# Summing the softmax over heads by three contiguous additions instead of one strided reduction

### What is the reference?

```python
N, E = (512, 16384)
D_IN, D_OUT, H = (512, 512, 8)
...
scores = jnp.einsum('nhd,mhd->nhm', q, k) / np.sqrt(HEAD)
adj = jnp.zeros((N, N), jnp.float32).at[edge_index[0], edge_index[1]].set(1.0)
scores = jnp.where(adj[:, None, :] == 0, -1000000000.0, scores)
attn = jax.nn.softmax(scores, axis=1)
attn_out = jnp.einsum('nhm,mhd->nhd', attn, v).reshape(N, D_OUT)
attn_out = attn_out @ Wo + bo
h1 = _layer_norm(x + attn_out, g1, be1)
```

### Which lines change?

Where one `tensor_reduce` read the tile with the heads innermost, heads 0 to 3 are added to heads 4 to 7 (128 x 1024), the halves of that are added (128 x 512), and the last two (128 x 256) give the sum. The partial sums lie in a part of the tile `y` that is free at that time. The semaphore of the sum now counts three per step. The two waits that stood before the reduction stand before the last addition.

```diff
+        sums = y[:, 0:2, :].rearrange("p t (h n) -> p (t h) n", n=HALF)
...
-                eng.wait_ge(s["s_sum"], u + 1)
+                eng.wait_ge(s["s_sum"], 3 * u + 3)
...
             def sum_heads(u):
                 eng.wait_ge(s["s_exp"], u + 1)
+                need(eng, s["s_sum"], 3 * u)
+                eng.tensor_tensor(sums[:, :, :], S3[u % 3][:, 0:4, :], S3[u % 3][:, 4:8, :], ALU.add).then_inc(s["s_sum"], 1)
+                eng.wait_ge(s["s_sum"], 3 * u + 1)
+                eng.tensor_tensor(sums[:, 0:2, :], sums[:, 0:2, :], sums[:, 2:4, :], ALU.add).then_inc(s["s_sum"], 1)
+                eng.wait_ge(s["s_sum"], 3 * u + 2)
                 need(eng, s["att_ready"], u - 1)
                 need(eng, s["att_rest"], u - 1)
-                eng.tensor_reduce(ssm[:, u % 2, :], S3[u % 3].rearrange("p h n -> p n h"), AX.X, ALU.add).then_inc(s["s_sum"], 1)
+                eng.tensor_tensor(ssm[:, u % 2, :], sums[:, 0, :], sums[:, 1, :], ALU.add).then_inc(s["s_sum"], 1)
```

### What did one profiled run look like?

One profiled execution on the slowest core, in us unless ns is written; L12 is line 12 of the kernel. 1 busy time (PEld: TensorE's weight loads), 2 busy tenths in 40 slices (PEclk: granted clock), 3 DMA queues, 4 the chain that ended last, 5 costly groups with the idle time before them and its releaser, 6 DMA issues.

```text
span 886.8 us, 13493 instructions
## 1 busy us (share of the span) xinstructions
PE 794.2 (90%) x3767; PEld 595.8 (67%) x3768; DVE 633.6 (71%) x1094; ACT 431.2 (49%) x838; POOL 330.4 (37%) x314
## 2 busy tenths in 40 slices
PE   7949989778789995899999999999999998779993
PEld 5737867555334742788888888888888643747672
DVE  6897626999865640699999998989898326335557
ACT  2313221223225221687878788878887325432232
POOL 2270040333305004776565666666640004420122
PEclk9979989888999997699999999999999989579997
DMA  9321130500220086776565555555542000000001
GB/s 245 127 64 59 59 122 1 190 1 1 63 91 0 1 292 192 152 157 131 116 124 118 121 116 119 117 125 118 118 89 70 4 0 19 0 1 0 0 0 48
DMA packets 41672, 74.70 MB, mean 84 GB/s; under 512 B 12723, under 2 KB 17227, under 8 KB 41262
## 3 DMA queue, kind: packets, MB, share of 16 engines
q0 software_dynamic: 18352, 46.24, 23.7%
q1 hardware_dynamic: 23294, 28.13, 10.0%
HBM read 66.75 MB, written 7.60 MB: 84 GB/s over the span
## 4 chain that ended last, share of the span: by engine, by line
PE 75%; DVE 14%; issue 4%; ACT 3%; DMA 1%; POOL 1%; DVEq 0%; ACTq 0%; SPq 0%; POOLq 0%
PE banks L681 10%; PE banks L917 7%; PE banks L918 7%; PE banks L916 7%; PE banks L929 7%; PE banks L710 7%; PE banks L687 3%; PE banks L894 3%; PE banks L945 3%; PE banks L688 3%; PE banks L689 3%; PE banks L911 2%; DVE smx L1162 2%; PE banks L899 2%; PE banks L900 2%
## 5 line engine op out<-in xcount | busy, mean ns | idle before, releaser
L397 POOL DMA_INDIRECT WA<-dst_table,idx_now x68 | 115.3, 1696 | 23.4 <-issue 20.1
L917 PE MATMUL banks<-w_lo,h_hi 128*128 128x512 f32 x272 | 108.0, 397 | 0.0
L916 PE MATMUL banks<-w_hi,h_hi 128*128 128x512 f32 x272 | 107.9, 397 | 0.0
L918 PE MATMUL banks<-w_hi,h_lo 128*128 128x512 f32 x272 | 107.9, 397 | 0.0
L710 PE MATMUL banks<-oh_cnt,oh_src 128*128 128x512 f32 x272 | 80.6, 419 | 16.0 <-DVE oh_cnt L1091 16.0
L388 POOL DMA_INDIRECT WA<-src_table,idx_now x68 | 73.2, 1077 | 36.9 <-POOL idx_now L384 26.4
L929 PE MATMUL banks<-oh,mB 128*128 x600 | 74.2, 269 | 0.9 <-issue 0.9
L929 PEld LDWEIGHTS banks<-oh,mB 128*128 128x128 f32 x600 | 72.6, 191 | 2.1 <-issue 1.9
L1288 DVE SCALAR_TENSOR_TENSOR mB<-uB,banks 128x512 f32<-128x512 f32 x68 | 46.8, 688 | 26.1 <-ACT uB L592 25.7
L710 PEld LDWEIGHTS banks<-oh_cnt,oh_src 128*128 128x128 f32 x272 | 47.7, 196 | 26.1 <-issue 14.3
L590 ACT ACTIVATE uB<-uB 128x512 f32<-128x512 f32 x68 | 43.1, 633 | 40.8 <-DVE uB L1310 40.8
(11 more groups left out here) (245 smaller groups left out, 1947.2 us busy)
## 6 DMA issues: line engine op xcount, KB each, us to landing
WA<-in_L_gnn_W SPq DMA_DIRECT2D x6, 1024.0 KB, 7.1
eaT<-eaT_dram SPq DMA_DIRECT2D x34, 128.0 KB
WA<-in_L_gnn_W POOLq DMA_DIRECT2D x4, 1024.0 KB, 9.2
eaT_dram<-eaT_out SPq DMA_DIRECT2D x3, 1280.0 KB, 4.5
WA<-in_L_gnn_Ws SPq DMA_DIRECT2D x3, 1024.0 KB, 15.5
WA<-in_edge_attr SPq DMA_DIRECT2D x2, 768.0 KB, 10.2
WA<-src_table,idx_now POOLq DMA_INDIRECT x68, 3.5
WA<-dst_table,idx_now POOLq DMA_INDIRECT x68, 4.7
```

What stands on the lines that cost most here:

```text
L397: eng.indirect_dma_start(out=G[:, 2 * k + j, :], out_offset=None, in_=dst_table, in_offset=bass.IndirectOffsetOnAxis(ap=idx_now[:, k, 2 + ...
L916: eng.matmul(to, hi, w2_hi[:, c, :], start=False, stop=False)
L917: eng.matmul(to, hi, w2_lo[:, c, :], start=False, stop=False)
L918: mm = eng.matmul(to, lo, w2_hi[:, c, :], start=False, stop=(c == NT - 1))
```

### How fast was the old version?

| | |
|---|---|
| time, median of 3 runs | 883.74 us (883.23 to 885.55) |
| profiled execution's own time | 888.56 us |
| its span | 886.8 us |
| mean granted TensorE clock | 0.933 of full speed |
| busy: TensorE matmul / VectorE / ScalarE / GpSimd | 90% / 71% / 49% / 37% |
| chain that ended last: TensorE / VectorE | 75% / 14% of the span |
| first and last sum over heads start | 154.0 us and 228.0 us |

### What was predicted before the run?

VectorE was taken to set the pace in the 8 attention steps. The first saves 1.30 us, the second loses about 0.8 us, six lose 0.41 us each: about 2.0 us more, 885.7 us, range 882.5 to 888.0 us.

### Did it help?

About level: a run takes 0.44% more time than it did.

The changed kernel took 889.36 us (median of 12 runs, 884.23 to 892.36) against 884.42 us for the kernel before beside it (12 runs, 882.98 to 889.05). The ratio is 1.0044, which is that of the means (889.00 and 885.13 us), with a 95% interval of 1.0022 to 1.0065, that is 3.9 us slower (1.9 to 5.7); the medians lie 4.9 us apart. The profiled execution of the changed kernel took 886.29 us, with a span of 884.5 us and a mean granted TensorE clock of 0.939.

What follows compares the result with a forecast made beforehand.

Steps and rivals of the forecast that it cites:

- within 0.3%: Whole kernel time: chance 0.56 of staying within 0.3%, against 0.14 faster and 0.30 slower by more than that.
- the wait that was forecast: Attention step shown: the first addition stands behind GpSimd's multiplication from 186.96 to about 188.67; 0.41 us lost a step.
- The loss in the attention: Eight attention steps: one saves 1.30 us, one loses about 0.8 us, six lose 0.41 us each; about 2.0 us more.
- first step, no GpSimd beside it: First attention step: with no GpSimd multiplication beside the sum, the additions save 1.30 us.
- second step: Second attention step: the sum starts right behind the weights, about 0.4 us earlier against GpSimd, and loses about 0.8 us.
- next five steps: Attention, five of the six steps after the second: each loses 0.41 us; the six together lose 2.5 us.
- last step, to the last weighted values: Attention, last of the six steps after the second: loses 0.41 us like the others.
- the case that was forecast: VectorE in the attention: an addition of two SBUF tiles is held up by GpSimd's multiplication; a one-input reduction is not.
- the one from the stage to the time: Whole kernel: about 2.0 us more in the attention's sums was carried straight to a time of 885.7 us.
- The rival that the prediction named: Attention sums: additions do not wait for GpSimd, seven steps save 1.30 us each, about 874.5 us; no chance of its own.
- Its price: The rival's attention saving without waits: 1.30 us in each of seven steps, additions 2.40 us against the reduction's 3.70 us.
- One row of the old trace: Attention's end, line 1193: an addition starts at 234.22 while GpSimd multiplies until 236.50, taking 2.83 us instead of 0.68 us.

Runs made afterwards that it cites:

- the second set of runs: The changed kernel timed again with no edit, beside the kernel before on one chip: 888.62 us (12 runs), ratio 1.0034 (1.0013 to 1.0055).
- the kernel with the plain delay: Kernel before, reduction kept, one more one-input VectorE operation (128 x 512) behind the sums of steps 2 to 6: 888.50 us, ratio 1.0035.

### Why was the prediction wrong?

The prediction was that the three additions, 1.30 us cheaper than the reduction by their sizes, would lose 0.41 us a step, because the first of them would stand until GpSimd's multiplication was done; in sum 2.0 us more, 885.7 us, with a range of 882.5 to 888.0 us and "within 0.3%" as the likeliest outcome. The kernel took 889.36 us, by the ratio 0.44% more (0.22% to 0.65%).

**The main cause of the slowdown** is the wait that was forecast. In these traces the first addition, which reads two SBUF tensors on VectorE, did not do its work while GpSimd multiplied SBUF tensors. It was recorded with 2.90 to 2.92 us instead of 1.22 us in each step but the first two, one step went from 10.27 to 10.66 us, and the attention from 91.43 to 93.51 us. With GpSimd's multiplication moved behind the sum, and nothing else altered, the same addition took 1.23 us and the step 8.98 us. The attention fell to 83.05 us, and the kernel took 878.43 us where the kernel before the change took 886.29 us on that chip; the ratio on record is 0.73% less (0.46% to 1.00%), the medians give 0.89%. With the reduction in place of the additions the same move brought no gain, and the reduction stayed at 3.66 us. The Trainium skill, "SBUF — State Buffer", section "SBUF: two separate sides", states the rule: a VectorE operation with two SBUF inputs and a GpSimd operation that reads SBUF exclude each other, and the later one waits for the whole of the earlier. By that rule the first addition should start its work when GpSimd's multiplication ends; the trace agrees to 0.14 us, with about 188.96 us, an estimate from the recorded end less 1.22 us, against 189.10 us.

**The loss in the attention held, in its mechanism and in its sum.** Read from one maximum over heads to the next:

| part of the attention | forecast | trace |
|---|---|---|
| first step, no GpSimd beside it | -1.30 us | -1.37 us (10.36 to 8.99) |
| second step | +0.8 us | +1.23 us (12.35 to 13.58) |
| next five steps | 5 x 0.41 us | +1.94 us (51.35 to 53.29), 0.39 us each |
| last step, to the last weighted values | +0.41 us | +0.28 us (17.37 to 17.65) |
| sum | +2.0 us | +2.08 us |

That the sums agree to 0.1 us is in part luck: the second step lost 0.4 us more than forecast, and the other rows make up for most of it. The 0.4 us stand in one place. The four small operations that prepare the inverted mask take 1.81 us instead of 1.42 us; the step begins earlier, and they now run beside GpSimd's DMA issues. The kernel before, and then the changed one:

```profile
161.69 1.49 POOL L360 DMA_DIRECT2D WA<-in_L_gnn_W  x2
163.47 1.42 DVE L1183 TENSOR_SCALAR hT<-mask 128x512 f32<-128x512 f32 x4
...
161.78 1.64 POOL L361 DMA_DIRECT2D WA<-in_L_gnn_W  x2
162.17 1.81 DVE L1189 TENSOR_SCALAR hT<-mask 128x512 f32<-128x512 f32 x4
```

In all three traces with the additions they lie side by side and the four take 1.80 to 1.89 us, in all three with the reduction they do not and the four take 1.42 us. No run isolates this; these operations have one tensor input, so it is not the case that was forecast.

**The step that failed is the one from the stage to the time: everything outside the attention was put at nothing.** The prediction added 2.0 us to 883.74 us, the median of three runs. From there the measured median is made up of 0.68 us by which the kernel before came out higher in 12 runs (884.42 us), 2.08 us in the attention, and 2.86 us that lie in neither; this last term took the time beyond 888.0 us, and its cause stays open. The prediction gives no working for the width of its range, 2.3 us upward. The three runs that it had agreed closely (883.23 to 885.55 us), but the kernel before scatters more widely: on another occasion its median was 886.29 us in 32 runs, with single runs from 882.1 to 891.16 us. Within one kernel the time goes with the granted clock: of the 12 runs of the changed kernel, the one with a mean granted clock of 0.945 took 884.23 us, and those at 0.930 and 0.932 took 889.55 and 892.36 us. The forecast as a ratio, 1.0022, lies on the lower edge of the first interval (1.0022 to 1.0065) and inside that of the second set of runs (1.0013 to 1.0055); as a time with a range of 5.5 us it did not hold, and "within 0.3%" was given too much weight with a middle only 0.7 us below that line.

The rival that the prediction named, additions that do not wait for GpSimd and about 874.5 us (its sum gives 874.6 us), is refuted for the changed kernel. Its price was nearly right once GpSimd was out of the way: 9.1 us were put on it, and the attention then shrank by 8.4 us.

**What stays open** is the time above the attention's 2.08 us. By the medians the changed kernel cost 4.9 us in the first set and 2.3 us in the second, by the ratios 3.9 and 3.0 us, and both intervals contain the attention's share alone. So it is not shown that the change costs anything behind the attention. Nor is the excess particular to the additions: with the reduction kept and plain operations added, 1.69 us more in the attention came out as 0.35% (0.15% to 0.55%), and with the reduction kept and only GpSimd moved, 0.11 us more came out as 0.29% (0.05% to 0.52%). The mean granted clock was 0.939 in the 32 runs of the kernel before, 0.937 in both sets of the changed one, 0.936 in the kernel with the plain delay and 0.935 in the last named, which fits a slower TensorE elsewhere; for the kernel before beside the first set it is not on record. A straight line through the 32 runs gives 0.6 us for each 0.001 of clock, so 0.002 stand for about 1.2 us; this is an estimate from these runs. Whether such edits lower the clock, or these sets fell so, no run decides.

### What carries over to other kernels?

Before a one-input operation of VectorE is replaced by cheaper two-input ones, look at what GpSimd does in that very stretch: here 1.29 us a step were there to be gained (10.27 to 8.98 us) and 0.39 us were lost, until GpSimd's work was moved beside operations that read PSUM. One row of the old trace was enough to foresee it and to size it: an addition of known price, 0.68 us, that took 2.83 us beside GpSimd. Where executions scatter by 1%, forecast the stage from the trace but the time from the scatter of many runs.

### What did the runs show of the hardware?

The waiting goes both ways, and its price is hidden in what looks like an operation's own time. GpSimd's multiplication of 128 x 1024 elements was recorded with 3.40 us in the kernel before, and takes 2.34 us when VectorE's multiplication of the same size no longer runs ahead of it. The addition of 128 x 1024 elements that comes behind GpSimd's multiplication was recorded with 2.90 us, and takes 1.23 us without it. Of two reductions over heads from 128 x 2048 to 128 x 256, the maximum, which reads PSUM, takes 2.28 us, and the sum, which reads SBUF, 3.70 us. The sum is hardly faster with GpSimd out of the way (3.66 us); whether the operation or the memory makes the difference, no run separates.
